# Removing the barrier ahead of the FFN: the last output tile among the first gate and up blocks

## The diff under test

The barrier and its drains are gone. SyncE issues each of the first four `stg` loads when one of the last tile's four output products is done. GpSimd's queue loads the first x, now into a buffer of its own (`xq0`, in the place of the down outputs), after the x2 store of tile 14, and its scales behind it; the scales are stored per super-tile. The first piece is rounded by ScalarE between two square roots of tile 15. Tile 15's quantization (VectorE at blocks 0 and 1), its rounding (ScalarE at block 1), its transposes (TensorE at block 3), their copies (ScalarE at block 4) and the last store of x (GpSimd, behind the write-back of tile 3) stand among the first blocks. Later super-tiles use `xq1`, and waits that the barrier had covered are written out. The diff, without the declarations of semaphores and two waits inside the Hadamard transform:

```diff
@@ -251,6 +250,7 @@
         cursor = qkv_at + 4096
         yt = [sbt("yt%d" % i, [128, D], BF16) for i in range(2)]
         gt = [sbt("gt%d" % i, [128, D], BF16) for i in range(2)]
+        cursor = qkv_at + 24576
         xqb = [sbt("xqb0", [128, D], BF16)]
         cursor = over
         t1 = sbt("t1", [128, D])
@@ -277,17 +277,18 @@
         cursor = over + 8 * 8192
         stgi = [sbt("stgi%d" % i, [128, 4096], I32) for i in range(NSTG)]
         cursor = over + 17 * 8192
-        tds = [sbt("tds%d" % i, [128, 1024]) for i in range(4)]
-        cursor = over + 17 * 8192
-        tdsi = [sbt("tdsi%d" % i, [128, 1024], I32) for i in range(4)]
-        cursor = over + 17 * 8192
-        xq = sbt("xq", [128, FC * G], BF16)
+        xq1 = sbt("xq1", [128, FC * G], BF16)
         ring = [sbt("ring%d" % i, [128, 4096], F8) for i in range(NRING)]
-        xq1_at = cursor
+        dn_at = cursor
         dn = sbt("dn", [128, GT * D], BF16)
         after_dn = cursor
-        cursor = xq1_at
-        xq1 = sbt("xq1", [128, FC * G], BF16)
+
+        cursor = dn_at
+        xq0 = sbt("xq0", [128, FC * G], BF16)
+        cursor = dn_at
+        tds = [sbt("tds%d" % i, [128, 1024]) for i in range(4)]
+        cursor = dn_at
+        tdsi = [sbt("tdsi%d" % i, [128, 1024], I32) for i in range(4)]
         cursor = after_dn
         tdo = [sbt("tdo%d" % i, [128, 1024], F8) for i in range(2)]
         cursor = after_dn
...
@@ -439,6 +440,10 @@
         def store_xq(pool, s):
             pool.wait_ge(tx_out, 2 * GT * (s + 1))
             pool.dma_start(out=xq_s[s], in_=xqT[:, :]).then_inc(xq_st, 16)
+            pool.wait_ge(qs_rdy, GT * (s + 1))
+            pool.dma_start(out=os_s[0:1, s * G:(s + 1) * G].rearrange("o (t p) -> p (o t)", p=128),
+                           in_=cols[:, CO_OS + s * GT:CO_OS + (s + 1) * GT],
+                           allow_slow_non_contiguous=True).then_inc(os_st, 16)
 
         block = es.enter_context(nc.Block())
 
@@ -505,12 +510,13 @@
                 if t >= 3:
                     load_res(t - 1)
             load_res(NT - 1)
-            sync.drain().then_inc(stage_done, 1)
-            sync.wait_ge(stage_done, NENG)
+
 
             for j in range(IC):
                 if j >= NSTG:
                     sync.wait_ge(tn_rdy, j - NSTG + 1)
+                else:
+                    sync.wait_ge(o_done, 4 * (NT - 1) + j + 1)
                 sync.dma_start(out=stg[j % NSTG][:, :], in_=wgu[j]).then_inc(stg_in[j % NSTG], 16)
 
             def ring_load(r, src):
@@ -598,23 +604,19 @@
                 pool.dma_start(out=x2_s[t * 128:(t + 1) * 128, :], in_=xr[t % 2][:, :]).then_inc(x2_st[t % 2], 16)
                 if t % 4 == 0 and t > 0:
                     store_xq(pool, t // 4 - 1)
-            store_xq(pool, NSUP - 1)
-            pool.dma_start(out=os_s[0:1, :].rearrange("o (t p) -> p (o t)", p=128),
-                           in_=cols[:, CO_OS:CO_OS + NT], allow_slow_non_contiguous=True).then_inc(xq_st, 16)
-            pool.wait_ge(xq_st, 16 * (NSUP + 1))
-            pool.wait_ge(x2_st[0], 16 * NT // 2)
-            pool.wait_ge(x2_st[1], 16 * NT // 2)
-            pool.drain().then_inc(stage_done, 1)
-            pool.wait_ge(stage_done, NENG)
+                if t == NT - 2:
+
+                    pool.wait_ge(yg_rdy, NT)
+                    pool.wait_ge(xq_st, 16)
+                    pool.dma_start(out=xq0[:, :], in_=xq_s[0]).then_inc(xq_in, 16)
+                    pool.wait_ge(os_st, 16)
+                    pool.dma_start(out=SBG[:, :], in_=os_s[0:1, 0:G].broadcast_to([128, G])).then_inc(sbg_in, 16)
 
             def load_x_of(s):
 
-                if s > 0:
-                    pool.wait_ge(wt_used, RG[s - 1] + IC)
-                    pool.wait_ge(sg_rdy, IC * s)
-                if s == 2:
-                    pool.wait_ge(td_rdy, NTD)
-                pool.dma_start(out=xq[:, :], in_=xq_s[s]).then_inc(xq_in, 16)
+                pool.wait_ge(wt_used, RG[s - 1] + IC)
+                pool.wait_ge(sg_rdy, IC * s)
+                pool.dma_start(out=xq1[:, :], in_=xq_s[s]).then_inc(xq_in, 16)
                 pool.dma_start(out=SBG[:, :], in_=os_s[0:1, s * G:(s + 1) * G]
                                .broadcast_to([128, G])).then_inc(sbg_in, 16)
 
@@ -644,14 +646,20 @@
                     if q + 2 < (s + 1) * n:
                         x2_half(q + 2)
 
-            load_x_of(0)
             for j in range(IC):
                 pool.wait_ge(tn_rdy, j + 1)
                 if j >= 2:
                     pool.wait_ge(tn_st[j % 2], 16 * (j // 2))
                 pool.dma_start(out=tgu_s[j], in_=ring[j % NRING][:, :]).then_inc(tn_st[j % 2], 16)
+                if j == 3:
+                    store_xq(pool, NSUP - 1)
                 if j == IC // 2:
 
+                    pool.wait_ge(xq_st, 16 * NSUP)
+                    pool.wait_ge(os_st, 16 * NSUP)
+                    pool.wait_ge(x2_st[0], 16 * NT // 2)
+                    pool.wait_ge(x2_st[1], 16 * NT // 2)
+                    pool.wait_ge(xn2_rdy, NT)
                     pool.dma_start(out=xq1[:, :], in_=xq_s[1]).then_inc(xq_in, 16)
             pool.wait_ge(sg_rdy, IC)
             pool.dma_start(out=SBG[:, :], in_=os_s[0:1, G:2 * G].broadcast_to([128, G])).then_inc(sbg_in, 16)
...
@@ -909,7 +917,7 @@
             seq(vector.tensor_scalar(out=cols[:, CO_MW:CO_MW + 3], in0=bank[7][:, 0:3], scalar1=1.0 / (I * D), scalar2=QEPS,
                                      op0=ALU.mult, op1=ALU.max))
             vector.reciprocal(out=cols[:, CO_WS:CO_WS + 3], in_=cols[:, CO_MW:CO_MW + 3]).then_inc(mw_out, 1)
-            for t in range(NT + 1):
+            for t in range(NT):
                 if t + 2 < NT:
                     y_center(t + 2)
                 if t > 0:
@@ -918,8 +926,6 @@
                     y_scale(t + 2)
                 if t > 0:
                     quant_clip(t - 1)
-                if t == NT:
-                    break
                 p = t % 2
                 for q in range(4):
                     vector.wait_ge(o_rdy, 4 * t + q + 1)
@@ -949,8 +955,6 @@
                 seq(vector.reciprocal(out=c_(CO_XR), in_=c_(CO_XR)))
                 vector.scalar_tensor_tensor(out=c_(CO_NX), in0=c_(CO_XMV), scalar=-1.0, in1=c_(CO_XR),
                                             op0=ALU.mult, op1=ALU.mult).then_inc(nx_rdy, 1)
-            vector.drain().then_inc(stage_done, 1)
-            vector.wait_ge(stage_done, NENG)
 
 
             bg = collections.deque()
...
@@ -1087,6 +1094,10 @@
             def ternary(j):
 
                 vector.wait_ge(act_tn, 2 * (j + 1))
+                if j == 0:
+                    vector.wait_ge(yg_rdy, NT)
+                    for i in range(3):
+                        vector.wait_ge(g_st[i], 16 * len(range(i, NG * NT, 3)))
                 if j >= NRING:
                     i = j - NRING
                     vector.wait_ge(wt_used, i + 1)
@@ -1118,6 +1129,11 @@
                     if n >= 2:
                         vector.wait_ge(h_rdy, n - 1)
                     vector.tensor_tensor(out=sg[n % 2][:, :], in0=psg, in1=SBG[:, :], op=ALU.mult).then_inc(sg_rdy, 1)
+
+                    if n == 0:
+                        quant_scale(NT - 1)
+                    if n == 1:
+                        quant_clip(NT - 1)
                     pull(count, r)
                     if s == 1:
                         ternary_down(2 * jo)
@@ -1263,6 +1279,14 @@
                 g_out(12 + i)
                 sums(sums_of_g(i))
 
+            def rounded(j):
+
+                scalar.wait_ge(stg_in[j % NSTG], 16 * (j // NSTG + 1))
+                for w in range(2):
+                    sl = slice(w * 2048, (w + 1) * 2048)
+                    scalar.activation(out=stgi[j % NSTG][:, sl], in_=stg[j % NSTG][:, sl], func=AF.Identity,
+                                      scale=c_(CO_WS + w)).then_inc(act_tn, 1)
+
 
             def y_out_t(t):
 
@@ -1302,36 +1326,28 @@
 
             scalar.wait_ge(blk_done, NBLK)
             y_out_t(0)
-            for t in range(NT + 1):
+            for t in range(NT):
                 if t > 0:
                     x2_norm(t - 1)
-                if t < NT:
-                    o_out(t, 0)
+                o_out(t, 0)
                 if t > 0:
                     x2_round(t - 1)
-                if t < NT:
-                    o_out(t, 1)
-                    if t + 1 < NT:
-                        y_out_t(t + 1)
-                    o_out(t, 2)
-                    o_out(t, 3)
-                    scalar.wait_ge(ov_rdy, t + 1)
-                    scalar.activation(out=c_(CO_OR), in_=c_(CO_OR), func=AF.Sqrt).then_inc(os_rdy, 1)
-                    scalar.wait_ge(xv_rdy, t + 1)
-                    scalar.activation(out=c_(CO_XR), in_=c_(CO_XR), func=AF.Sqrt).then_inc(xs_rdy, 1)
-                if t > 0:
+                o_out(t, 1)
+                if t + 1 < NT:
+                    y_out_t(t + 1)
+                o_out(t, 2)
```

(46 more changed lines are left out.)

## What the kernel has to compute

```python
# end of attention
x = x + _layernorm((_layernorm(y) * silu(xn @ wg.T)) @ wo.T)
# start of the FFN, xn2 = _layernorm(x)
def act_quant(x):      # per token
    scale = 128 / clip(max(abs(x), axis=-1), 1e-5)
    return clip(round(x * scale), -128, 127) / scale
def weight_quant(w):   # ternary, one scale per matrix
    scale = 1 / clip(mean(abs(w)), 1e-5)
    return clip(round(w * scale), -1, 1) / scale
def bitlinear(x, w):   return act_quant(x) @ weight_quant(w).T
h = silu(bitlinear(xn2, w_gate)) * bitlinear(xn2, w_up)
y = act_quant(fwht(h)) @ weight_quant(w_down).T
x = x + _layernorm(y)
```

## The kernel as it stood

| | before |
|---|---|
| time, median of 3 runs | 5261.6 us (5248.47 to 5468.45) |
| profiled execution, its own time | 5242.22 us |
| its span, slowest core | 5240.7 us |
| spans of the 8 cores | 5195.0 to 5240.7 us |
| PE busy | 4538.2 us, 87% |
| DVE, ACT, POOL busy | 47%, 27%, 8% |
| DMA | 838.67 MB, mean 160 GB/s |
| mean granted clock of the 8 cores | 0.939 to 0.947 |

### Its profile

How to read it: one execution, slowest core, us unless ns; L and a number is a source line. 1 busy time by engine, 2 the same in 40 slices (tenths; PEclk the granted TensorE clock), 3 DMA queues, 4 the chain that set the end, 5 groups by cost and what they waited for, 6 DMA issues and landing times.

```text
span 5240.7 us, 61092 instructions; the slowest of 8 cores (5195.0 to 5240.7 us)
## 1 busy us (share of the span) xinstructions
PE 4538.2 (87%) x22290; PEld 2103.5 (40%) x22290; DVE 2477.9 (47%) x2787; ACT 1393.9 (27%) x2129; POOL 395.4 (8%) x605
## 2 busy tenths in 40 slices
PE   4888898988979688398997988888999989999995
PEld 2444444444534344143342433333444434444442
DVE  3323433443431488355668358853345633438411
ACT  2222223333333244365653433001110001110000
POOL 0000000000011000022222322000000000000000
PEclk8999999999989899699998999999999999999997
DMA  6587347667578644599985887233222332222442
GB/s 140 142 220 205 115 134 182 175 181 186 173 191 233 194 167 177 184 327 325 328 274 167 255 212 215 69 67 117 77 73 91 83 117 73 74 76 73 98 129 85
DMA packets 180292, 838.67 MB, mean 160 GB/s; under 512 B 23072, under 2 KB 23072, under 8 KB 158752
## 3 DMA queue, kind: packets, MB, share of 16 engines
q1 hardware_dynamic: 122544, 572.58, 35.5%
q0 software_dynamic: 57456, 262.20, 18.5%
HBM read 784.34 MB, written 109.07 MB: 170 GB/s over the span
## 4 chain that ended last, share of the span: by engine, by line
PE 58%; DMA 25%; DVE 11%; issue 3%; ACT 2%; POOL 0%; DVEq 0%; POOLq 0%; SPq 0%; ACTq 0%
PE PA L1411 17%; PE PA L1614 11%; PE PA L1608 11%; DMA tgu_s<-ring 9%; PE PA L1639 8%; DMA mst<-wgu 4%; PE PB L1639 4%; DMA mst<-wd 2%; DVE ot L1007 2%; PE PT L1639 2%; PE PS L1639 2%; DMA out<-x2h 2%; DMA xt<-x_own 2%; DVE cols L734 1%; DMA xt<-x_pref 1%
## 5 line engine op out<-in xcount | busy, mean ns | idle before, releaser
L1608 PE MATMUL PA<-xq,ring 128*128 128x512 bf16 x4096 | 932.3, 381 | 82.0 <-DVE ring L1094 76.8
L1411 PE MATMUL PA<-slab,X 128*128 128x512 bf16 x4096 | 942.8, 390 | 41.9 <-ACT kp L1178 25.9
L1614 PE MATMUL PA<-xq,ring 128*128 128x512 bf16 x4096 | 947.1, 385 | 0.0
L1608 PEld LDWEIGHTS PA<-xq,ring 128*128 128x128 fp8e4 x4096 | 400.7, 98 | 574.6 <-issue 100.9
L1411 PEld LDWEIGHTS PA<-slab,X 128*128 128x128 bf16 x4096 | 404.1, 100 | 523.4 <-issue 93.4
L1614 PEld LDWEIGHTS PA<-xq,ring 128*128 128x128 fp8e4 x4096 | 405.9, 99 | 493.5 <-issue 30.9
L1639 PE MATMUL PA<-ring,reg 128*128 128x512 fp8e4 x2048 | 453.2, 384 | 27.5 <-DMA ring<-td_s 25.2
L1411 PE MATMUL PA<-X,slab 128*128 128x512 bf16 x2048 | 458.0, 381 | 0.0
L768 DVE TENSOR_REDUCE acols<-mst 128x1 f32<-128x1024 f32 x192 | 230.8, 1213 | 421.4 <-DMA mst<-wd 211.5
L1354 ACT ACTIVATE sg<-sg 128x512 f32<-128x512 f32 x256 | 160.7, 628 | 983.4 <-DVE sg L1120 983.2
L1120 DVE TENSOR_TENSOR sg<-PA,SBG 128x512 f32<-128x512 f32 x256 | 176.5, 690 | 395.3 <-PE PA L1608 395.1
(11 more groups left out here) (176 smaller groups left out, 3867.8 us busy)
## 6 DMA issues: line engine op xcount, KB each, us to landing
mst<-wgu SPq DMA_DIRECT2D x256, 512.0 KB, 5.5
stg<-wgu SPq DMA_DIRECT2D x64, 2048.0 KB, 23.0
ring<-tgu_s SPq DMA_DIRECT2D x192, 512.0 KB, 3.3
mst<-wd SPq DMA_DIRECT2D x128, 512.0 KB, 5.8
tds<-wd POOLq DMA_DIRECT2D x128, 512.0 KB, 6.5
ring<-td_s SPq DMA_DIRECT2D x128, 512.0 KB, 3.3
xt<-x_own SPq DMA_DIRECT2D x32, 1024.0 KB, 5.1
tgu_s<-ring POOLq DMA_DIRECT2D x64, 512.0 KB, 15.5
```

The costliest lines, as they stand in the source:

```text
L1411: m = pe.matmul(out=bank[b % 3], lhsT=lhsT, rhs=rhs, start=(k == 0), stop=(k == FC - 1), skip_group_check=True)
L1608: m = pe.matmul(out=psg, lhsT=wt[:, k * 128:(k + 1) * 128], rhs=xs[:, k * G:(k + 1) * G], start=(k == 0), stop=(k == FC - 1), skip_group_c ...
L1614: m = pe.matmul(out=psu, lhsT=wt[:, D + k * 128:D + (k + 1) * 128], rhs=xs[:, k * G:(k + 1) * G], start=(k == 0), stop=(k == FC - 1), skip ...
```

## Measured

Run time went down by 0.73%.

The changed kernel takes 0.9927 of the time of before, 95% interval 0.9909 to 0.9946: 38 us less of 5261.6, by the interval 28 to 48. By the 2% bound that is no change; it is clear of noise. The profiled execution took 5202.82 us (before: 5242.22). Executions in which one die ran at a lower clock are left out of every comparison; the plain median of all is 5294 us for that reason.

What follows compares the result with a forecast made beforehand. The prediction took the stage from 2166 to 2700 us as bound by DMA bytes: loads 63 us earlier, less 12 us for 4 MB moved in, is 51 us; 5261.6 - 51 is about 5210 us, range 5183 to 5238.

Steps and rivals of the forecast that it cites:

- First ternary tile: Start of the gate matmuls: waits for VectorE's statistics and scales behind 2 MB of x; end put at 2132 to 2135 us.
- Counted by the first matmul: Gain measured at the first gate matmul, before the bytes moved into the saturated stretch are charged: 59 to 62 us.
- The bound by bytes: DMA-bound stretch from 2166 to 2700 us: weight loads start 63 us earlier, less 12 us for 4 MB moved in, 51 us.
- The last tile's parts amid the first blocks: First gate blocks: 6 us of ScalarE, 4 of VectorE and 2 of TensorE were to hide mostly under DMA.
- the 12 us: Saturated stretch: 4 MB (last 2 MB of x, 1 MB of x2, tile 14's 1 MB store) at 323 GB/s.
- The way to slower: First blocks: transposes and x's store delay write-backs, ring buffers free late, DMA drains over 60 us; about 5275 us, slower 0.02.
- The gain should reach the end: After this stage nothing waits for a fixed time, so the 51 us should carry through to the kernel's end.

## Afterwards

### Why the prediction was right, and where its sum missed

**The outcome and its cause.** The forecast was 5210 us, 51 us less than before, within 2%; measured were 38 us less (ratio 0.9927, 0.9909 to 0.9946; 5223 us by that ratio). So it was right in the outcome and the way, and a third too high in the gain. The main cause is the one named: between the last output matmul and the first gate matmul lay 81.5 us of drain, barrier and first loads on the slowest core, and without the barrier 29.0. On the mean of the cores the first block ends 55.5 us sooner after the last output matmul. A kernel with the barrier and only the new buffers won nothing: 5244.7 us beside 5223 to 5236 of before.

**First ternary tile forecast at 19 to 22 us after the last output matmul: too early.** On the slowest core it ended 28.7 us behind (2153.96 for the first of two, against 2125.24), on the mean of the cores 24.3. Right was that the row of scales behind the 2 MB of x would end the wait; its size was off. VectorE waited 11.98 us for it; the row landed 34.1 us after its issue on the slowest core, and 24.0 before. In both kernels it shared the engines with the 2 MB x and the first weight loads; in the changed one a 1 MB store stands ahead of it in the queue as well. Which of these made it late was not tested. Counted by the first matmul 59 to 62 us were forecast; 52.5 came from slowest core to slowest core, and 55.8 on the mean of the cores.

**The bound by bytes: it fits.** The step said that the loads' 63 us lead shrinks by 4 MB that move into the saturated stretch, 12 us, to 51. With the last scales' store taken out of super-tile 0 the gain at the end of super-tile 0 was 50.9 us (547.7 us after the last output matmul against 598.6 before). The two profiles were not taken side by side, and 2.7 of these us lie in the stretch from block 16 to 63, which is alike in both (379.1 and 381.8 us); without them it is 48.2.

**The last tile's parts amid the first blocks mostly hide under DMA: right.** With that store put off the gain was 54.9 us at block 0 and 55.1 at block 5, with those parts in between. In the changed kernel it fell by 3.7 us there; the blocks ran late on four cores, the ones whose neighbour had stored its scales by then.

**What failed: the 12 us as the whole price of the moved parts.** The gain fell from 55.5 us at block 0 to 31.3 at block 63, by 24.2. The sum counted the bytes of x and x2 and left out the last 512 scales, 2 KB stored in single 4-byte elements. While that store is in flight the DMA engines are full and carry little: 181 GB/s at a share of 1.02, where the same window of the same core shows 338 GB/s at 0.99 with the store put off. Each core is slowed twice, once for its own store and once for that of its neighbour (cores 0 and 1, 2 and 3, and so on): core 1 fell to 99 GB/s from 2172 to 2180 us, while its own store was issued at 2177.3 and core 0's at 2154.8. Putting off that store alone, on all cores, brought the end of super-tile 0 15.9 us forward. The warning stood in the trace of before: in its chain of waits the store of all 2048 scales, 8 KB, took 15.76 us in a drain that held little beside it but the last 2 MB of x, which landed in 11.7. The Trainium skill, in "DMA: Bandwidth & Descriptors", section "Rules for kernel authors", says that a non-contiguous last dimension lowers to one descriptor per element; the packets under 512 B agree, 797 in 80 us with the store in ScalarE's queue against 308 with the store put off. In GpSimd's queue its elements don't show as packets of their own (192 under 512 B in 60 us).

**The way to slower, put at 5275 us: its mechanism appeared, at a third of its size.** It said that the store of x in GpSimd's queue holds up the write-backs of ternary tiles and the ring buffers come free late, for over 60 us. The wait was there, 23.3 us of VectorE before one tile and 19.7 us of TensorE. But as a reason it was the lesser one. With x and scales moved to ScalarE's queue together the gap was gone (block 6 at 85.6 us instead of 102.2), but the scales took 56 us to land, and the ratio to before stayed where it was, 0.9922. With the scales put off, moving the 2 MB of x to ScalarE's queue gave 2.7 us by block 16 and nothing by the end of super-tile 0, 549.6 us instead of 547.7. The Trainium skill, in "DMA: Bandwidth & Descriptors", section "Queues, rings and completion order", says that each DMA engine takes turns between the queues that have work for it; the 287 GB/s over 60 us beside the scales in a queue of their own, down from 312 in the kernel that stored them later, fit that.

**"The gain should reach the end": it grew.** It was 31.9 us at the end of super-tile 1 and 42.0 at the end of the span. The 10 us come in three steps of about 3.3 us, one in each of three down stages, where the cores of before need 92 to 101 us between the second and third output group (in the second and third stage 56 to 63) and the changed kernel 91 to 92 (55 to 56). With the new buffers and the barrier one core still had 98, and with the changed kernel run again one core had 94. So the buffers don't explain it. The traces point to how two neighbouring cores stand to each other. Each down stage stores 512 scales in the same way and loads them back at once. In before the cores of three of the four pairs store them only 4 to 9 us apart in the first stage, and on cores 1, 4 and 7 the load falls into the neighbour's store and takes 16.1 to 16.4 us to land; these are the three cores with 98 to 101 us. In the changed kernel the two cores of each pair are 21 to 23 us apart, and no such load takes over 8.2 us. No run was made to test it. That this came on top was luck: no step of the forecast had it, and without it the gain would have been 32 against the 51 forecast.

### What to carry to other kernels

When work moves out of an idle gap into a stretch in which the DMA engines are full, price it by the time it holds them, not by its bytes: 2 KB per core in 4-byte elements cost 16 us here, the neighbour's share included, and 4 MB in long rows were forecast at 12. A small strided store beside a saturated stream is moved to where nothing waits behind it; another queue did not help here, and right ahead of a load that was needed at once it cost 9 of its 16 us again. A barrier is worth what lies between the last matmul before it and the first behind it, less what its idle time had hidden.

### What the runs showed that was not expected

- The 512 scales landed after 24.5 to 35.9 us in GpSimd's queue and after 55.2 to 58.5 us in ScalarE's, while the 2 MB issued just before them landed in 16.5 to 27.2 us. While they were under way 0.51 MB of the weight loads' packets filled 65% of the engines' time for 10 us.
- A core's store of scales slows its neighbour as much as itself: in the changed kernel's traces all 8 cores fall under 110 GB/s for several us at two times, 21 to 32 us apart, and each time together with their neighbour. With the store put off none does in super-tile 0's first 100 us.
- TensorE's wait of 19.7 us cost more than itself: the granted clock fell to 0.50 (1.2 GHz) from 2222 to 2232 us, and the 16 matmuls from 2232.95 on took 4.92 us, where 16 take 3.62 us at the full clock.
- A stretch that is alike in all these kernels, the DMA-bound blocks 16 to 63, took 376.6 us with both stores on ScalarE's queue and 381.8 and 383.4 us in the profiles of before and of the changed kernel. On one chip it took 380.1 us in the changed kernel, 379.1 with the scales put off, and 383.6 with x on ScalarE's queue as well. These 1 to 7 us stand against effects of 3 to 16, so the price of the scales' store was taken from kernels run on one chip and looked at at block 16 too.
